# Two normalized residual layers: eight token chunks begun during the load instead of six

**Trace summary.** One profiled execution on the slowest core, in us unless ns is written; L12 is line 12 of the kernel. 1 busy time (PEld: TensorE's weight loads), 2 busy tenths in 40 slices (PEclk: granted clock), 3 DMA queues, 4 the chain that ended last, 5 costly groups with the idle time before them and its releaser, 6 DMA issues.

```text
span 392.9 us, 4216 instructions; the slowest of 8 cores (389.8 to 392.9 us)
## 1 busy us (share of the span) xinstructions
PE 355.2 (90%) x1536; PEld 291.7 (74%) x1536; DVE 257.9 (66%) x458; ACT 205.5 (52%) x299; POOL 60.1 (15%) x51
## 2 busy tenths in 40 slices
PE   0049599899999999999998999999999999999996
PEld 0037487688888888888886788888888888888884
DVE  0486888976689998898578864555545444455432
ACT  0757776965754544445435654454554544445432
POOL 0051230000499000005475000000000000000000
PEclk9999699999999999999999999999999999999999
DMA  7999994100000000000000022222112222222223
GB/s 170 322 309 310 313 326 150 27 2 0 1 2 0 2 0 0 2 0 0 3 1 0 3 107 107 108 107 77 68 71 108 108 107 107 108 107 107 108 94 119
DMA packets 18452, 35.92 MB, mean 91 GB/s; under 512 B 1024, under 2 KB 1024, under 8 KB 18432
## 3 DMA queue, kind: packets, MB, share of 16 engines
q1 hardware_dynamic: 18432, 35.66, 27.4%
HBM read 18.88 MB, written 16.78 MB: 91 GB/s over the span
## 4 chain that ended last, share of the span: by engine, by line
PE 75%; DVE 10%; POOL 4%; ACT 3%; DMA 3%; issue 2%; SPq 1%; POOLq 0%; ACTq 0%
PE acc L328 25%; PE acc L329 25%; PE acc L330 25%; DMA ring<-x 3%; POOL ring L283 2%; ACT x_parts L345 2%; DVE x_parts L553 2%; DVE input_stats L479 2%; DVE w_lo L546 1%; SPq L240 1%; DVE per_channel L513 1%; POOL rstd L278 1%; ACT w_hi L353 1%; DVE sum_stats L487 0%; DVE group_stats L521 0%
## 5 line engine op out<-in xcount | busy, mean ns | idle before, releaser
L328 PE MATMUL acc<-x_parts,w_lo 128*128 128x512 f32 x512 | 202.0, 395 | 33.9 <-DVE w_lo L546 31.6
L329 PE MATMUL acc<-x_parts,w_hi 128*128 128x512 f32 x512 | 201.3, 393 | 0.0
L330 PE MATMUL acc<-x_parts,w_hi 128*128 128x512 f32 x512 | 201.1, 393 | 0.0
L553 DVE SCALAR_TENSOR_TENSOR x_parts<-ring,moments,x_parts 128x512 fp32r<-128x512 f32 x128 | 102.6, 820 | 91.7 <-ACT x_parts L363 87.5
L363 ACT ACTIVATE x_parts<-ring,moments 128x512 fp32r<-128x512 f32 x122 | 86.8, 722 | 135.1 <-PE acc L330 116.4
L328 PEld LDWEIGHTS acc<-x_parts,w_lo 128*128 128x128 f32 x512 | 97.5, 190 | 56.4 <-DVE x_parts L553 35.9
L330 PEld LDWEIGHTS acc<-x_parts,w_hi 128*128 128x128 f32 x512 | 97.4, 190 | 20.6
L329 PEld LDWEIGHTS acc<-x_parts,w_hi 128*128 128x128 f32 x512 | 97.4, 190 | 20.0
L560 DVE TENSOR_TENSOR ring<-ring,acc 128x512 f32<-128x512 f32 x96 | 62.0, 681 | 15.6 <-ACT acc L382 15.6
L382 ACT ACTIVATE acc<-acc,bias 128x512 f32<-128x512 f32 x96 | 62.4, 656 | 16.5 <-PE acc L330 15.8
L487 DVE BATCH_NORM_STATS2 sum_stats<-ring 128x6 f32<-128x512 f32 x64 | 39.8, 677 | 2.3 <-POOL ring L283 2.2
(11 more groups left out here) (30 smaller groups left out, 49.7 us busy)
## 6 DMA issues: line engine op xcount, KB each, us to landing
out<-ring SPq DMA_DIRECT2D x15, 1024.0 KB, 4.3
ring<-x SPq DMA_DIRECT2D x4, 1536.0 KB, 17.2
ring<-x SPq DMA_DIRECT2D x8, 512.0 KB, 14.3
ring<-x SPq DMA_DIRECT2D x12, 256.0 KB, 13.0
ring<-x SPq DMA_DIRECT2D x4, 768.0 KB, 18.3
w_raw<-w SPq DMA_DIRECT2D x8, 256.0 KB, 11.7
out<-ring SPq DMA_DIRECT2D x4, 256.0 KB, 2.0
bias<-b SPq DMA_DIRECT2D x1, 4.0 KB, 11.6
```

Of the source, the lines that this page charges most:

```text
L328: pe.matmul(bank, w_lo[l][:, k, cols], x_hi[:, s], start=opens(u, k), stop=False)
L329: pe.matmul(bank, w_hi[l][:, k, cols], x_lo[:, s], start=False, stop=False)
L330: pe.matmul(bank, w_hi[l][:, k, cols], x_hi[:, s], start=False, stop=closes(u, k)).then_inc(steps_done, 1)
L553: dve.scalar_tensor_tensor(x_lo[:, s], ring[:, k, chunk_of(u)], moments[:, layer_of(u), k, 0, 0:1], x_hi[:, s].bitcast(F32), ALU.add, ALU. ...
```

**Old kernel.**

- time, median of 3 runs: 394.61 us (394.34 to 394.95)
- the profiled execution's own time: 394.72 us
- its span on the slowest core: 392.9 us
- TensorE busy: 355.2 us, 90% of the span
- VectorE / ScalarE / GpSimd busy: 257.9 / 205.5 / 60.1 us
- chain that ended last, by engine: PE 75%, DVE 10%, POOL 4%, ACT 3%, DMA 3%
- granted TensorE clock, 40 to 60 us: 0.83 (1.00 in the 20 us before and after)

**Computes.**

```python
def _gn(v, G=32, eps=1e-5):                      # per image, per group of 16 channels
    B_, H_, W_, C_ = v.shape
    g = v.reshape(B_, H_, W_, G, C_ // G)
    m = jnp.mean(g, axis=(1, 2, 4), keepdims=True)
    s = jnp.var(g, axis=(1, 2, 4), keepdims=True)
    return ((g - m) / jnp.sqrt(s + eps)).reshape(v.shape)

# x: (8, 64, 128, 512) float32, W: (512, 512), b: (512)
x = x + jnp.tanh(jnp.einsum('btsd,do->btso', _gn(x), L0_W) + L0_b)
x = x + jnp.tanh(jnp.einsum('btsd,do->btso', _gn(x), L1_W) + L1_b)
```

**Modification.** Eight units are begun in the load and six of them are put aside (four before); 16 items stand ahead of the first item of channel tile 3 (12 before), five ahead of tile 1 (four before). The 4-slot ring holds through item 26, since two more kept sums lie in the place of the upper four slots. GpSimd makes the high parts of four more items. The sums of the input write their unused elementwise results as one byte to a tile of their own, and the second of tile 1 stands before `keep_part(1)`. The `input_stats` tile shares its place with `sum_stats`, and `moments` has one layer's room. VectorE's owed statistics (those not made in their unit) are spread over more places.

```diff
-EARLY = 6
-KEPT_AFTER = {0: 0, 1: 0, 2: 1, 3: 1}
-RESUMED = (3, 2, 1, 0)
-EARLY_ITEMS = [(0, 0), (1, 0), (2, 0), (3, 0), (2, 1), (3, 1), (4, 0), (4, 1), (5, 0), (5, 1), (4, 2), (5, 2),
-               (4, 3), (5, 3), *((u, k) for u in RESUMED for k in range(KEPT_AFTER[u] + 1, KT))]
+EARLY = 8
+KEPT_AFTER = {0: 0, 1: 0, 2: 0, 3: 1, 4: 1, 5: 2}
+RESUMED = (5, 4, 3, 2, 1, 0)
+EARLY_ITEMS = [(0, 0), (1, 0), (2, 0), (3, 0), (4, 0), (3, 1), (4, 1), (5, 0), (5, 1), (6, 0), (6, 1), (5, 2), (6, 2),
+               (7, 0), (7, 1), (7, 2), (6, 3), (7, 3), *((u, k) for u in RESUMED for k in range(KEPT_AFTER[u] + 1, KT))]
...
-SHORT_RING = 12
-POOL_HIGHS = [(2, 0), (3, 0), (4, 0), (4, 1), (5, 0), (5, 1)]
-POOL_UNITS = (*RESUMED, *range(CHUNKS - 4, CHUNKS))
+IN_SLOTS = (4, 5)
+SHORT_RING = 26
+POOL_HIGHS = [(2, 0), (3, 0), (4, 0), (5, 0), (5, 1), (6, 0), (6, 1), (7, 0), (7, 1), (7, 2)]
+POOL_UNITS = (*RESUMED[2:], *range(CHUNKS - 4, CHUNKS))
...
+        def slot_free(u, k):
+            before = slot_before[u, k]
+            if before:
+                return steps_done, last_use[before]
+            if slots[u, k] >= KT:
+                return sum_made(IN_SLOTS[0], KT - 1)
+            return None
...
             invert(0, 0)
             high(2, 0)
             high(3, 0)
             high(4, 0)
+            high(5, 0)
             invert(0, 1)
-            high(4, 1)
-            high(5, 0)
             high(5, 1)
+            high(6, 0)
+            high(6, 1)
             invert(0, 2)
+            high(7, 0)
+            high(7, 1)
+            high(7, 2)
             invert(0, 3)
...
-                terms = x_parts[:, :, KT:].rearrange("p h s t -> p h (s t)")[:, :, 0:SUMMED_TOKENS // 2]
+                terms = unused_terms[:, :]
...
             sum_input(1, 0)
             keep_part(0)
+            sum_input(1, 1)
             keep_part(1)
-            sum_input(1, 1)
-            high(2, 1)
+            keep_part(2)
+            high(3, 1)
             split_w(0, 1)
...
+            lows((6, 2), (7, 0))
             whole_input(3, 1)
+            lows((7, 1), (7, 2))
+            low(6, 3)
+            low_w(0, 3)
+            lows((7, 3), (5, 3), (4, 2))
+            add_all(6)
             low(4, 3)
+            owed_stats(2)
+            low(3, 2)
+            add_all(7)
+            low(3, 3)
+            merge(5)
+            owed_stats(2)
...
             for u in range(EARLY + 1, CHUNKS - 3):
                 during(u)
-            owed_stats(3)
+            owed_stats(4)
...
-            owed_stats(3)
+            owed_stats(0)
```

More of the change, by code:

```diff
@@ L30 @@
 GROUPS_IN_Q = Q // PER_GROUP
-EARLY = 6
-KEPT_AFTER = {0: 0, 1: 0, 2: 1, 3: 1}
-RESUMED = (3, 2, 1, 0)
-EARLY_ITEMS = [(0, 0), (1, 0), (2, 0), (3, 0), (2, 1), (3, 1), (4, 0), (4, 1), (5, 0), (5, 1), (4, 2), (5, 2),
-               (4, 3), (5, 3), *((u, k) for u in RESUMED for k in range(KEPT_AFTER[u] + 1, KT))]
-HALVES = {(0, False): 0, (1, False): 1, (2, False): 0, (3, False): 1, (4, False): 0, (5, False): 1,
-          (3, True): 0, (2, True): 1, (1, True): 0, (0, True): 1}
-SHORT_RING = 12
-POOL_HIGHS = [(2, 0), (3, 0), (4, 0), (4, 1), (5, 0), (5, 1)]
-POOL_UNITS = (*RESUMED, *range(CHUNKS - 4, CHUNKS))
+EARLY = 8
[3 more added lines that the diff above has]
+               (7, 0), (7, 1), (7, 2), (6, 3), (7, 3), *((u, k) for u in RESUMED for k in range(KEPT_AFTER[u] + 1, KT))]
+HALVES = {(0, False): 0, (1, False): 1, (2, False): 0, (3, False): 1, (4, False): 0, (5, False): 1,
+          (6, False): 0, (7, False): 1,
+          (5, True): 0, (4, True): 1, (3, True): 0, (2, True): 1, (1, True): 0, (0, True): 1}
+IN_SLOTS = (4, 5)
+SHORT_RING = 26
+POOL_HIGHS = [(2, 0), (3, 0), (4, 0), (5, 0), (5, 1), (6, 0), (6, 1), (7, 0), (7, 1), (7, 2)]
+POOL_UNITS = (*RESUMED[2:], *range(CHUNKS - 4, CHUNKS))
 PIECES = [1, 6, 3, 2, 2, 1, 1]
@@ L107, in preact_conv_stack @@
         w_lo.append(sb("w_lo1", [P, KT, CHANNELS], F32R))
-        x_parts = sb("x_parts", [P, 2, SLOTS, CHUNK], F32R)
-        x_hi, x_lo = x_parts[:, 0], x_parts[:, 1]
+        x_parts = [sb("x_parts0", [P, 2, KT, CHUNK], F32R)]
+        with nc.sbuf_tensor("late_sums", [P, 2, KT, CHUNK], F32) as late_sums:
+            pass
+        x_parts.append(sb("x_parts1", [P, 2, KT, CHUNK], F32R))
         th = sb("th", [P, TH_SLOTS, CHUNK])
         more_sums = sb("more_sums", [P, KT, CHUNK])
-        parts = [early_sums[:, 0], early_sums[:, 1], th, more_sums]
+        parts = [early_sums[:, 0], early_sums[:, 1], th, more_sums, late_sums[:, 0], late_sums[:, 1]]
         bias = sb("bias", [P, LAYERS * KT])
-        stats = [sb("input_stats", [P, KT, len(COUNTED) * BN + BN // 2]), sb("sum_stats", [P, KT, CHUNKS * BN])]
+        with nc.sbuf_tensor("input_stats", [P, KT, len(COUNTED) * BN + BN // 2], F32) as input_stats_tile:
+            pass
+        stats = [input_stats_tile, sb("sum_stats", [P, KT, CHUNKS * BN])]
         centre = sb("centre", [P, KT, 2])
@@ L126, in preact_conv_stack @@
         spread = sb("spread", [P, 2, GROUPS_IN_Q, PER_GROUP])
-        moments = sb("moments", [P, LAYERS, KT, 2, Q])
+        moments = sb("moments", [P, KT, 2, Q])
+        unused_terms = sb("unused_terms", [P, SUMMED_TOKENS], mybir.dt.uint8)
         var_eps = sb("var_eps", [P, LAYERS, KT])
@@ L220, in bank_read, with x_hi, x_lo @@
             return (tanh_done, output_count[v, o]) if v in POOL_UNITS else sum_made(v, o)
+        def x_hi(s):
+            return x_parts[s // KT][:, 0, s % KT]
+        def x_lo(s):
+            return x_parts[s // KT][:, 1, s % KT]
+        def slot_free(u, k):
[5 more added lines that the diff above has]
+            return None
         def th_of(u, o):
@@ L287, in high @@
                 pool.wait_ge(mean_ready, k + 1)
-                if slot_before[u, k]:
-                    pool.wait_ge(steps_done, last_use[slot_before[u, k]])
-                pool.tensor_scalar(x_hi[:, slots[u, k]], ring[:, k, u], moments[:, 0, k, 0, 0:1], None, ALU.add)\
+                if slot_free(u, k):
+                    pool.wait_ge(*slot_free(u, k))
+                pool.tensor_scalar(x_hi(slots[u, k]), ring[:, k, u], moments[:, k, 0, 0:1], None, ALU.add)\
                     .then_inc(pool_hi_ready, 1)
@@ L327, in _ @@
                 s = slots[u, k]
-                pe.matmul(bank, w_lo[l][:, k, cols], x_hi[:, s], start=opens(u, k), stop=False)
-                pe.matmul(bank, w_hi[l][:, k, cols], x_lo[:, s], start=False, stop=False)
-                pe.matmul(bank, w_hi[l][:, k, cols], x_hi[:, s], start=False, stop=closes(u, k)).then_inc(steps_done, 1)
+                pe.matmul(bank, w_lo[l][:, k, cols], x_hi(s), start=opens(u, k), stop=False)
+                pe.matmul(bank, w_hi[l][:, k, cols], x_lo(s), start=False, stop=False)
+                pe.matmul(bank, w_hi[l][:, k, cols], x_hi(s), start=False, stop=closes(u, k)).then_inc(steps_done, 1)
         @block.scalar
@@ L334, in sum_input @@
             def sum_input(k, i):
-                halves = ring[:, k, SUMMED.start:SUMMED.stop].rearrange("p c t -> p (c t)").rearrange("p (h t) -> p h t", h=2)
-                terms = x_parts[:, :, KT:].rearrange("p h s t -> p h (s t)")[:, :, 0:SUMMED_TOKENS // 2]
+                halves = ring[:, k, SUMMED.start:SUMMED.stop].rearrange("p c t -> p (c t)")
+                terms = unused_terms[:, :]
                 if i == 0:
@@ L360, in high @@
                     act.wait_ge(mean_ready, tile(l, k) + 1)
[L361 to L364, removed]
+                if slot_free(u, k):
+                    act.wait_ge(*slot_free(u, k))
+                act.activation(x_hi(slots[u, k]), ring[:, k, chunk_of(u)], ACT.Identity,
+                               bias=moments[:, k, 0, 0:1]).then_inc(hi_ready, 1)
             def keep_part(u):
@@ L412, in _ @@
             keep_part(0)
+            sum_input(1, 1)
             keep_part(1)
-            sum_input(1, 1)
-            high(2, 1)
+            keep_part(2)
+            high(3, 1)
             split_w(0, 1)
-            high(3, 1)
+            high(4, 1)
             sum_input(2, 0)
-            keep_part(2)
+            keep_part(3)
             sum_input(2, 1)
-            keep_part(3)
-            high(4, 2)
+            keep_part(4)
+            high(5, 2)
             split_w(0, 2)
-            high(5, 2)
+            high(6, 2)
             sum_input(3, 0)
             sum_input(3, 1)
-            high(4, 3)
+            keep_part(5)
+            high(6, 3)
             split_w(0, 3)
-            highs((5, 3), (3, 2), (3, 3), (2, 2), (2, 3), (1, 1), (1, 2))
+            highs((7, 3), (5, 3), (4, 2))
             act.wait_ge(bias_come, 16)
+            squash_all(6)
+            highs((4, 3), (3, 2))
+            squash_all(7)
+            high(3, 3)
+            squash_all(5)
+            highs((2, 1), (2, 2))
             squash_all(4)
-            highs((1, 3), (0, 1))
-            squash_all(5)
-            highs((0, 2), (0, 3))
+            highs((2, 3), (1, 1), (1, 2))
```

(73 more changed lines are left out.)

**Effect.** The kernel now needs 1.6% less time.

The changed kernel takes 388.38 us (387.20 to 388.97, 4 runs), the kernel before in the same comparison 394.78 us (394.34 to 395.29): a ratio of 0.984, interval 0.982 to 0.986, or 6.4 us less. The forecast was 388.6 us. The profiled execution's own time is 388.4 us, with a span of 386.6 us on core 7, now the slowest.

A forecast was written before the change was run, and what follows sets the result against it. TensorE was taken to bound the kernel from its first matmul. Of 8.7 us lost in the load, 1.2 and 1.0 remain, so 6.5 us won, less 0.5 for VectorE waits: 388.6 us, range 386.8 to 391.2.

The forecast's parts named there:

- Two waits of TensorE in the load: TensorE idle before tile 1 for 3.95 us and before tile 3 for 2.24 us, counted in the 8.7 us.
- a slow item: Item after the gap before tile 1, at the lower clock: 12 matmuls in 5.26 us instead of 2.76, costing 2.50 us.
- The earlier second sum of tile 1: Made earlier, but expected to gain nothing: GpSimd's inversion of tile 1 stays near 41.2 us, behind (5, 0)'s high part.
- A gap of 1.2 us stays before tile 1: Tile 1's weights still come at 43.4 us; one more item of 2.76 us shortens the 3.95 us gap to 1.2.
- Item (7, 1), unit 7 in tile 1, waits some 1.0 us: TensorE arrives at about 67.9 us; the low part stands behind tile 3's normalization: some 1.0 us of waiting.
- the fixed time: End of tile 3's whole normalization on VectorE, taken as near 68.5 us.
- a lower clock behind the wait of (7, 1): After TensorE's wait before item (7, 1), some 1.0 us, the sum held no term for slow matmuls.
- The reason given for tile 1: The 1.2 us gap before tile 1, shorter than the 2.24 us that left the clock up, should not lower it.
- waits of a nearly full VectorE: Later in the kernel VectorE is busy 29.25 of 30 us; 0.5 us of the gain taken back for waits.
- The case for a slower kernel: TensorE stalls about 0.5 us in each of 16 items after tile 3: 8 us lost, about 396 us, chance 0.06.
- the main path: More items ahead of tiles 1 and 3 fill TensorE's waits in the load, bringing back 6.5 of 8.7 us.

**Why the prediction came out.**

The change took the kernel from 394.78 to 388.38 us, forecast 388.6. The main cause is the four more items (an item is one unit with one channel tile, 12 matmuls) that TensorE has to do before channel tile 3 is ready. With three of the 16 items put behind the first item of tile 3, and their low parts with them, the kernel took 392.1 us: 3.7 of the 6.4 us were gone, TensorE stood 3.3 to 4.8 us before tile 3, and slow matmuls followed. The other 2.7 us no run isolates; one item more than before, 2.76 us of matmuls, was still ahead of tile 3. Moving only the second input sum of tile 1 ahead, in the kernel before, narrowed the gap before tile 1 from 4.0 to between 0.6 and 2.2 us on the four cores compared, but the wait before tile 3 was then 4.6 to 6.3 us instead of 2.0 to 3.0 there, and TensorE's stretch from first to last matmul was 362.4 us against 361.6.

Point by point:

- *Two waits of TensorE in the load, before tiles 1 and 3, and a slow item cost 8.7 us, and 6.5 of it comes back.* On core 3, the slowest before, the gaps fell from 3.95 to 0.58 and from 2.24 to 0.99 us, slow matmuls from 5.46 to 2.90 us, and the stretch by 7.4 us; over eight cores its median fell by 6.2 us. The mechanism held; on core 3, from which the sum was made, the two waits and the slow item gave back 7.1 us instead of 6.5.
- *The earlier second sum of tile 1 is worth nothing, because GpSimd inverts tile 1's deviation only behind the high part of (5, 0), the upper half in precision of unit 5's values in tile 0.* Held: with the sum put back in the changed kernel the stretch on cores 4 to 7 was 355.3 us against 355.4, and with the inversion moved ahead of that high part the gap before tile 1 went on six of eight cores and the kernel took 386.5 us.
- *A gap of 1.2 us stays before tile 1 and does not lower the clock.* It was 0.58 us on five cores and 1.15 on three, and no lower clock followed at tile 1. The size was up to 0.6 us too large: the weights were taken to come as long after the inversion as before. That was 2.2 us on core 3, with a low part of 1.14 us (started at 41.87 us) ahead of them on VectorE; after the change that low part was made at 39.59 us, VectorE stood ready, and it was 1.6 us.
- *Item (7, 1), unit 7 in tile 1, waits some 1.0 us, because its low part stands behind tile 3's normalization on VectorE, which ends near 68.5 us.* The wait was 0.8 to 1.0 us on seven cores (core 0 also waited 0.5 us for a kept copy one item sooner), and with that low part made ahead of the normalization it went on all eight. What failed is the fixed time. The normalization's end was taken from the trace before as if TensorE's progress did not move it. But already there, on core 3, VectorE waited 2.43 us (until 50.60 us) for a high part that GpSimd could make only when TensorE had freed its slot, and on seven of eight cores the trace after shows VectorE held 1.4 us by the high part of (7, 0), which waits for TensorE. That the normalization ended at 68.7 us on core 3 all the same was luck. With the inversion moved ahead I had expected (7, 1) to wait as much longer as the gap before tile 1 shrank, and no time won. That held on two cores of eight; on the other six tile 3's variance was ready 40.5 to 41.3 us after the first matmul instead of 41.6 to 42.6, and the kernel took 386.5 us.
- *Nothing was counted for a lower clock behind the wait of (7, 1).* The reason given for tile 1, a pause shorter than the 2.24 us that had left the clock up, would have held here too, and it failed on one core: on core 7 the wait of (7, 1) was 1.80 us, and eight starts behind it lie 0.43 us apart, 8 x 0.2 = 1.6 us more. Core 7 was then the slowest core, so the time kept part of what the other cores won: its span went from 391.2 to 386.6 us, core 3's from 392.9 to 386.2. In the one execution of four without a lower clock on core 7 the kernel took 387.2 us.
- *0.5 us go back for waits of a nearly full VectorE.* Mis-sized: it cost nothing. VectorE was busy 19.2 of 20 us behind tile 3, but TensorE had no gap there, and the 0.3 us one of before was gone. The case for a slower kernel, TensorE stalling 0.5 us in each of 16 later items, did not come.

So the main path was right, but that 388.38 us lies 0.2 us from the forecast is luck: three sizes were off and partly cancel. The gap before tile 1 and the price of VectorE were smaller, the slowest core's second wait larger, with a lower clock behind it.

**What to carry to other kernels.**

When one engine waits at several points of a load, count the work that it has ahead of the last one: closing an earlier gap alone moved the whole wait to the next tile. Before a time of the old trace is taken as a fixed deadline, follow what held it: here the statistics of the last tile waited on some cores for the load and on others, by way of a ring slot, for TensorE itself, and only the first kind gives nothing when TensorE comes sooner. A wait of an in-order engine holds all that stands behind it, so a short step on the critical path (an inversion of 0.6 us) belongs ahead of an operation that waits for a slot.

**What the runs showed of the hardware.**

The length of a pause did not alone tell whether the clock falls. A pause of 2.24 us left it up in the kernel before (core 3), one of 3.00 us on core 5 of the same profile was followed by fast matmuls and then by a stretch at a granted clock of 0.50 (70.4 to 73.5 us). One of 1.80 us on core 7 after the change was followed by five matmuls at full pace and then eight starts 0.43 us apart, and pauses of 1.88 and 2.06 us in the kernel with 14 items ahead were followed by none. After the pauses of 3.3 to 4.8 us in the kernel with 13 items ahead, matmuls ran slow on all eight cores. Why the clock fell on core 7 stays open.

The starts lie 0.427 us apart at the lower of the two clocks (1.2 GHz) and 0.227 at the upper (2.4 GHz, granted clock 1.00). The Trainium skill, "TensorE: Matmul & The Clock Gate", section "Wait — 56ns, not 53.3ns?", states 426.7 and 215.7 ns from start to start for 512 columns; the first agrees, the second is 11 ns less than these matmuls take.

GpSimd began the inversion of tile 1 at 41.82 us, when the high part ahead of it ended (40.29 + 1.56 = 41.85), on core 3, where the variance was ready at 38.7 us (38.53 + 0.16). The Trainium skill, "TensorE: Matmul & The Clock Gate", section "Architectural detail: the array is 16× 32×32, not 1× 128×128", calls the queues of ScalarE and VectorE strictly first in, first out, and GpSimd's so for each of its cores; the trace agrees.
